# Pairing edge-feature products in a graph network kernel, and counting one-hots for the index fetches

**Trace summary.** The page is one execution under the profiler, slowest core; times in us unless marked ns, Lnnn a source line. Parts: engine busy times, 40 slices in busy tenths (PEclk is TensorE's granted clock), DMA queues, the critical chain, the costliest instruction groups (busy, mean ns, idle before and its releaser), DMA issues.

```text
span 14395.8 us, 171565 instructions
## 1 busy us (share of the span) xinstructions
PE 9577.6 (67%) x42643; PEld 8939.0 (62%) x42644; DVE 5771.2 (40%) x11242; ACT 962.0 (7%) x2759; POOL 10275.4 (71%) x9743
## 2 busy tenths in 40 slices
PE   3899898577777577677677777677777444444442
PEld 3777777566766576676566666666666444444442
DVE  2333333345445344444433333333333433333334
ACT  1111111000000000000000000000000000000000
POOL 4777762677776577777377777577777688888885
PEclk5555555555555555555555555555555555555555
DMA  5333332222222122222122222222222344444444
GB/s 139 75 75 74 72 72 43 48 53 49 50 52 49 36 55 55 50 49 51 40 54 53 53 53 53 49 53 53 53 53 52 61 71 70 70 70 70 70 70 114
DMA packets 950565, 876.75 MB, mean 61 GB/s; under 512 B 565875, under 2 KB 686785, under 8 KB 946363
## 3 DMA queue, kind: packets, MB, share of 16 engines
q0 software_dynamic: 492512, 429.29, 19.6%
q1 hardware_dynamic: 457947, 446.47, 10.8%
HBM read 779.88 MB, written 95.10 MB: 61 GB/s over the span
## 4 chain that ended last, share of the span: by engine, by line
POOL 57%; issue 19%; PE 16%; DVE 3%; DMA 3%; SPq 0%; POOLq 0%; ACT 0%; DVEq 0%; ACTq 0%
POOL ring L533 31%; POOL sums L551 15%; POOL linN L533 8%; PE acc L807 6%; PE acc L746 6%; POOL hN L533 3%; DMA sums<-ring,idxb 2%; PE acc L808 1%; PE acc L721 1%; DMA relrow<-rel_d 1%; PE acc L714 0%; DVE accS L1279 0%; DMA big<-sums 0%; PE acc L737 0%; PE acc L733 0%
## 5 line engine op out<-in xcount | busy, mean ns | idle before, releaser
L533 POOL DMA_INDIRECT ring<-tabS,idxb x3232 | 3049.5, 944 | 1250.9 <-issue 984.4
L533 POOL DMA_INDIRECT ring<-tab,idxb x2496 | 2373.2, 951 | 1393.4 <-issue 754.9
L551 POOL DMA_INDIRECT sums<-ring,idxb x1616 | 2519.1, 1559 | 604.9 <-issue 440.2
L1136 DVE TENSOR_TENSOR hot<-sm,relC 128x1024 f32<-128x1024 f32 x1010 | 1236.3, 1224 | 3428.9 <-PE acc L761 2502.4
L757 PE MATMUL acc<-ring,hot 128*128 128x65 f32 x6464 | 1482.9, 421 | 1203.4 <-DMA ring<-tabS,idxb 1203.4
L757 PEld LDWEIGHTS acc<-ring,hot 128*128 128x128 f32 x6464 | 1408.8, 330 | 1278.7 <-issue 1278.7
L533 POOL DMA_INDIRECT linN<-tab,idxb x1776 | 1737.2, 978 | 541.3 <-issue 541.3
L746 PEld LDWEIGHTS acc<-msg,hot 128*128 128x128 f32 x9696 | 1994.9, 321 | 167.0 <-issue 166.7
L746 PE MATMUL acc<-msg,hot 128*128 128x68 f32 (+1 forms) x9696 | 2015.5, 408 | 121.7 <-DVE msg L1266 111.8
L812 PE MATMUL acc<-dstN,hot 128*128 x6464 | 1447.4, 423 | 515.6 <-DVE hot L1130 513.7
L880 PE MATMUL acc<-dstN,hot 128*128 x3232 | 741.4, 424 | 1570.5 <-DVE hot L1130 1570.5
(11 more groups left out here) (239 smaller groups left out, 6245.1 us busy)
## 6 DMA issues: line engine op xcount, KB each, us to landing
relrow<-rel_d SPq DMA_DIRECT2D x808, 256.0 KB
ring<-keyR_d SPq DMA_DIRECT2D x202, 512.0 KB, 4.8
efs<-eft_dram SPq DMA_DIRECT2D x202, 256.0 KB
ring<-tabS,idxb POOLq DMA_INDIRECT x3232
ring<-tab,idxb POOLq DMA_INDIRECT x2496
linN<-tab,idxb POOLq DMA_INDIRECT x1776
sums<-ring,idxb POOLq DMA_INDIRECT x1616, 3.2
sums<-linN SPq DMA_DIRECT2D x16, 1568.0 KB, 17.4
```

The lines of the kernel that those rows point to most:

```text
L533: pool.indirect_dma_start(slot(kind, j)[:, r, :], None, table, bass.IndirectOffsetOnAxis(ap=idxb[:, j, r:r + 1], axis=0)).then_inc(g_row[j ...
L551: pool.indirect_dma_start(sums_d[j * CH + r], bass.IndirectOffsetOnAxis(ap=idxb[:, j, r:r + 1], axis=0), sums_out[:, j, r * D:(r + 1) * D] ...
L1136: V.tensor_tensor(hot[:, j % 2, :].rearrange("p (s n) -> p s n", n=P), iotaS.unsqueeze(1).to_broadcast([P, CH, P]), relC[:, ds(k0, CH)].un ...
```

**Starting point.**

| | before |
|---|---|
| median time | 14405.71 us |
| profiled execution, its own time | 14397.7 us |
| its span | 14395.8 us |
| PE busy | 9577.6 us (67%) |
| VectorE (DVE) busy | 5771.2 us (40%) |
| ScalarE (ACT) busy | 962.0 us (7%) |
| GpSimd (POOL) busy | 10275.4 us (71%) |
| chain that ended last | POOL 57%, issue 19%, PE 16%, DVE 3%, DMA 3% |
| granted TensorE clock, mean | 0.51 |

**Computes.**

```python
h_src, h_dst = nfeats[src], nfeats[dst]
z_att = concatenate([h_src, h_dst, efeats], -1)
e = leaky_relu(z_att @ W_attn + b_attn, 0.01)[:, 0]
m = concatenate([h_src, efeats], -1) @ W_ne          # 64 + 64 -> 64
ex = exp(e - segment_max(e, dst)[dst])
alpha = ex / segment_sum(ex, dst)[dst]
z = segment_sum(alpha[:, None] * m, dst)
out = relu(concatenate([nfeats, z], -1) @ W_out)
```

**Patch.** Two things change. First, the feature tiles of steps 2q and 2q+1 are stacked: ScalarE copies the even one to partitions 0 to 63 and the odd one to 64 to 127 of `efP`, which is the second half of the buffer `hot` (the ef pass uses only its first half for bf16 one-hots while it scores). One matmul of 128 rows then multiplies both with the block-diagonal `rhsE`, 130 columns; the 3 bf16 columns of the four steps of a bank lie behind them. As the message stage writes fp32 one-hots over all of `hot`, the copies of a super-step now wait for `acc_free` of the one before. Second, the fetch of a `relrow` slot waits for the count of one-hots that DVE has made, and not for the scores of a chunk (ef) or for PE's score products (dot).

```diff
         efs = sb("efs", [P, 2, CH, P])
-        ef = efs[0:D, :, :, :]
         efR = efs[D:P, :, :, :]
+        efP = hot[:, :, CH * P // 2:CH * P].rearrange("p a (s e) -> p a s e", e=P)
...
-        rhsE = sb("rhsE", [D, 65])
+        rhsE = sb("rhsE", [P, 2, 65])
...
-                (rhsE[:, 0:D], w_ne[D:2 * D, :]), (rhsE[:, D:D + 1], w_attn[2 * D:3 * D, :]),
+                (rhsE[0:D, 0, 0:D], w_ne[D:2 * D, :]), (rhsE[0:D, 0, D:D + 1], w_attn[2 * D:3 * D, :]),
+                (rhsE[D:P, 1, 0:D], w_ne[D:2 * D, :]), (rhsE[D:P, 1, D:D + 1], w_attn[2 * D:3 * D, :]),
...
-            dots = Tally()
+            hots = Tally(2 * SCH)
...
                 def load_edges(m, j):
 
-                    if kind == "dot":
-                        sp.wait_ge(d_rdy, m + (dots.v - 1))
-                    else:
-                        sp.wait_ge(r_dve, m + (base["r_dve"] - 1))
+                    sp.wait_ge(hot_rdy, (m - j) * 2 + (hots.v + j - 1 if j > 1 else hots.v - SCH + j - 1))
                     hold(sp)
                     sp.dma_start(relrow[:, j % 2, :],
...
                         for r in range(CH):
-                            ins = A.copy(ef[:, j % 2, r, :], efRF[:, j % 2, ds(at[r], P)])
+                            side = slice(D * (r % 2), D * (r % 2) + D)
+                            ins = A.copy(efP[side, j % 2, r // 2, :], efRF[:, j % 2, ds(at[r], P)])
                         ins.then_inc(ef_rdy, 1)
 
                     def super_step(s, chunks):
+                        a.wait_ge(acc_free, t_af.next())
+                        hold(a)
                         if kind == "ef":
                             for j in range(chunks):
                                 spread(s * SUPER + j * CH, j)
                         if kind == "dot":
 
-                            a.wait_ge(acc_free, t_af.next())
-                            hold(a)
...
                                     pe.wait_ge(d_free, t_df.next())
+                                    if kind == "ef":
+                                        for q in range(grp // 2):
+                                            T.matmul(acc[:, g, q * 2 * ROWS:(q + 1) * 2 * ROWS],
+                                                     efP[:, j, g * (grp // 2) + q, :],
+                                                     rhsE[:, :, :].rearrange("p a w -> p (a w)"),
+                                                     start=True, stop=True)
                                     for r in range(grp):
                                         st = g * grp + r
                                         o = at[st]
                                         if kind == "ef":
-                                            d = acc[:, g, r * AC:(r + 1) * AC]
-                                            T.matmul(d[:, 0:65], ef[:, j, st, :], rhsE[:, :], start=True, stop=True)
-                                            ins = T.matmul(d[:, 65:68], hotB[:, j, st * P:(st + 1) * P],
+                                            c = grp * ROWS + 3 * r
+                                            ins = T.matmul(acc[:, g, c:c + 3], hotB[:, j, st * P:(st + 1) * P],
                                                            dstB[:, ds(o * 2, 3)], start=True, stop=True)
...
+            V.memset(rhsE[:, :, :], 0.0)
...
-                        d = acc[:, g, 0:4 * AC].rearrange("p (s c) -> p s c", c=AC)
-                        V.tensor_tensor(big[:, k * 65:(k + 4) * 65].rearrange("p (s w) -> p s w", w=65),
-                                        d[:, :, 0:65], slot(kind, j)[:, 4 * g:4 * g + 4, :], ALU.add)
-                        V.tensor_reduce(S[:, 1, k:k + 4], d[:, :, 65:68], X, ALU.add).then_inc(d_free, 1)
+                        V.tensor_tensor(big[:, k * 65:(k + 4) * 65], acc[:, g, 0:4 * ROWS],
+                                        slot(kind, j)[:, 4 * g:4 * g + 4, :].rearrange("p s w -> p (s w)"), ALU.add)
+                        V.tensor_reduce(S[:, 1, k:k + 4], acc[:, g, 4 * ROWS:4 * AC].rearrange("p (s c) -> p s c", c=3),
+                                        X, ALU.add).then_inc(d_free, 1)
```

More of the change, by code:

```diff
@@ L288, in gnn @@
         o_done = sem("o_done")
-        W_LOADS = 22
+        W_LOADS = 24
         LINKS = {1: 19, 4: 26}
@@ L472, in _ @@
                 free["b_free"].next(CHUNKS)
-                dots.next({"ef": 2, "dot": 1, "spline": 0}[kind] * CHUNKS)
+                hots.next(2 * CHUNKS)
             sp.wait_ge(k_room, 1)
@@ L636, in super_step @@
                                      Mx[:, 0:heads, :].rearrange("p h e -> p (h e)"), ACT.Exp).then_inc(e_rdy, 1)
-                    with loop(a, SUPERS - 1, [(t_tr, pairs), (t_e, 1), (t_f, 1)]
-                              + ([(t_af, 1)] + [(t, CH * 16) for t in rows] if kind == "dot" else
+                    with loop(a, SUPERS - 1, [(t_tr, pairs), (t_e, 1), (t_f, 1), (t_af, 1)]
+                              + ([(t, CH * 16) for t in rows] if kind == "dot" else
                                  [(t, SCH // 2 * 16) for t in efT] + [(t_rd, SCH)])) as s:
@@ L643, in _ @@
                 if li == 0:
-                    t_af.next(SUPERS)
                     for j in range(SLOTS):
@@ L682, in _ @@
         def _(pe):
-            t_hot, t_msg, t_df, t_s, t_tc, t_mr, t_ms, t_e, t_fr, t_acc = (Tally() for _ in range(10))
+            t_hot = Tally(2 * SCH)
+            t_msg, t_df, t_s, t_tc, t_mr, t_ms, t_e, t_fr, t_acc = (Tally() for _ in range(9))
             n_tmp, n_xT, n_ev = Tally(), Tally(), Tally()
@@ L1036, in _ @@
             link(V.tensor_copy(iotaS, iotaF[:, :]))
-            for s, k in ((d_free, 2), (b_free, 2), (ef_rdy, 2), (acc_free, 1), (p_ev, 1),
+            for s, k in ((d_free, 2), (b_free, 2), (ef_rdy, 2), (acc_free, 1), (p_ev, 1), (hot_rdy, 2 * SCH),
                          (r_dve, SLOTS), (r_act, SLOTS)):
```

**Effect.** Faster: a run takes 1.1% less time than it did.

The changed kernel takes 14238.64 us (median; 14236.27 to 14262.18), the kernel before 14402.92 us in the same comparison. The ratio is 0.9888, with a 95% interval of 0.987 to 0.9905: faster by 1.1%, or some 164 us.

What follows compares the result with a forecast made beforehand. The prediction took PE to pace edge-feature scoring before, and gathers after. 69 us of standing plus 83 us of tail make 152 us; 14405.7 - 155 gives 14250 us, range 14220 to 14310.

Steps and rivals of the forecast that it cites:

- The bound: Edge-feature pass: PE paces scoring at 0.73 us a step, gathers stand still for slots; the pass should turn gather-bound.
- The price of the paired product: Edge-feature scoring on PE: 130 columns estimated at 0.55 us, so two steps fall from 1.46 to about 0.8 us.
- What it is worth: Edge-feature pass: 69 us of standing gathers plus 83 us of tail, sum 152 us.
- the standing of the gathers: Edge-feature pass: GpSimd's gathers stood still 68.6 us waiting for slots that scoring frees; 69 us should go.
- the tail: Edge-feature pass: the 172.6 us it ran on after its last gather should fall by 83 us to about 90.
- The dot passes: The two dot passes: they keep their gather pace and gain perhaps 2 us each in their tails.
- The copies that now wait for the accumulator: Edge-feature pass: feature copies wait for the accumulator, adding 2 us to each super-step, less than the gathers let through.

**Why the prediction was right in its sum, and wrong about what the step's cost was.**

**The main cause.** A step is 128 edges, 8 steps are a chunk, and 16 chunks a super-step; four steps of scoring products make a bank. Scoring in the edge-feature pass was bound by PE before, and its cost fell below what the gathers of GpSimd allow. That PE paced it is shown by the order of its products: the kernel before with the new fetch waits took 14406.63 us, and 14243.64 us when the four fp32 products of each bank were issued ahead of its four small bf16 ones, a bank then taking 2.10 us in place of 2.93. That the gathers pace it now is shown by leaving half of those of this pass out: the changed kernel took 13879.97 us in place of 14238.64 us (a super-step 132.5 us in place of 155.4), while the kernel before kept its 168.7 us a super-step.

What sufficed for this is that PE's products stopped turning between 64 and 128 rows at every step. With fp32 products of the old width, one for each step, still in turn with the bf16 ones but over 128 rows, a step took 0.53 us in place of 0.73, and the kernel 14240.66 us: the whole gain, with no pairing. Of the 1.75 us that a bank lost in the changed kernel (2.93 to 1.18 us) some 0.8 us are this; the rest came with the halved number of wide products and with the small ones in a row, and was not needed. Whether that rest alone would have been enough was not run. The Trainium skill, in "TensorEngine Tiling (Array Packing)", section "Key Properties", says that changing the tiling mode drains TensorE. The Trainium skill, in "TensorEngine Tiling (Array Packing)", section "Available Configurations", lists tiles of 64 rows and tiles of 128 rows as different configurations. The traces are in line with this, though none shows a drain itself: in the kernel before, the load of the small product's weights starts with that product, 0.61 us behind the start of the product ahead of it, and with 128 rows everywhere it starts 0.22 us before its product.

**The bound (right).** The prediction said that PE paces scoring before, that the gathers of GpSimd then stood still for slots, and that the pass would turn gather-bound. The 68.6 us of standing are gone entirely.

**The price of the paired product (its size was off, harmlessly).** It was put at 0.55 us, between fp32 products of 68 and of 192 columns, with 0.12 us for each small product; so two steps at 0.8 us and a chunk at 3.4 us of PE time. Two steps take 0.59 us and a chunk 2.35 us: the two wide products of a bank 0.59 and 0.43 us, 0.51 us each on average, and the four small ones only 0.15 us together, since their weight loads run under the products ahead. The prediction carried 0.12 us for each small product over from a stream in which most of that was the turn. It missed that the saving has two parts: of the 1.75 us that a bank of four steps lost, 0.83 us came off already when the old products were only grouped by kind. And chunks still come 3.3 to 3.8 us apart, as other waits took over. The error did not reach the time, because PE is no longer what paces the pass.

**What it is worth (right, by two terms that miss in opposite ways).** The forecast was 69 us for the standing of the gathers plus 83 us for the tail, the time that the pass ran on behind its last gather. The tail fell from 172.6 to 73.4 us, 99 us. The stretch from the first gather to the last shrank from 2092.2 to 2033.2 us, only 59 us: of the 68.6 us of standing some 5 us were the 0.3 us that lie between any two gathers (16 waits), and the gathers themselves took 1540.7 us in place of 1536.3. The pass began 2 us later, and ended 156 us earlier: 99 + 59 - 2. That the two errors, 16 us one way and 10 us the other, offset each other is luck. The medians differ by 164 us; in the three other kernels here that reach the same time with all gathers made, the pass ended 157 to 164 us earlier.

**The dot passes (2 us each expected; the traces show about as much).** With the fetch waits alone the kernel took 14406.63 us against 14405.08, a ratio of 0.999 to 1.0009, which is 14 us to either side and cannot tell 4 us. The profiles tell a little more: in four executions with the new waits and gathers of 944 ns the first dot pass took 2259.7 to 2260.8 us and the second 2201.4 to 2202.9; in the two with the old waits it was 2262.7 and 2262.8, and 2203.4 and 2205.8. The profiled execution of the changed kernel, with gathers of 947 ns, took 2262.0 and 2209.6 us and does not show it. With the fetch waits alone the last super-step of each dot pass did get 6 to 8 us shorter, but the stretch up to it got 4 to 7 us longer, as the gathers of a pass went more slowly (2056 to 2059 us from first to last, against 2054 to 2055). Whether the earlier fetches do that to the gathers was not tested. With the paired products the same waits were worth some 19 us, between two comparisons whose intervals overlap: without them a chunk of scoring took 5.0 us and the kernel 14257.88 us.

**The copies that now wait for the accumulator (about right).** PE stood 8.55 us before the first product of a super-step in place of 5.18, so 3.4 us, where 2 were forecast. It lies beside the gathers, and shows once, in the last super-step.

**What stays open.** By how much PE may slow again before the pass turns back was to be measured by issuing every paired product twice. That took no longer on PE, since the granted clock rose to 0.87 in scoring. But the two kernels without pairing answer part of it: with 4.2 to 4.3 us of PE's products a chunk in place of 2.35 they took 14243.64 and 14240.66 us, so this much costs nothing that the times show. Where between 4.3 us and the 5.9 us of the kernel before the pass turns back was not measured.

**What to carry to other kernels.**

In a stream of small matmuls look at whether neighbouring ones use the same number of rows: here a turn between 64 and 128 rows and back cost 0.20 us of a 0.73 us step when all products were given 128 rows, and 0.28 us by the grouped order, and zero rows in the weights, or issuing products of one kind together, removed it without changing the arithmetic. Before cutting an engine's work, compute what the next engine allows in the same stage: here 128 gathers take 161 us of a 174 us super-step, so anything beyond 13 us saved on PE in each was bound to be hidden, the last one apart, and the simplest reordering was worth as much as the larger rewrite.

**What the runs showed of the hardware.**

- A weight load ran ahead of its product when all products had 128 rows, also from fp32 to bf16 (0.22 us ahead), and not at a turn between 64 and 128 rows. A stream of 64-row products alone does as well as one of 128-row ones: the records of the second to fourth product start 0.21 us apart, 0.43 us a product, as for the messages; with the turn behind them four took 1.90 us.
- An fp32 product of 130 columns costs little more than one of 65: 0.59 us for the first of a bank and 0.43 us for the second, against 0.43 us, all at a granted clock of 0.50. One of 192 columns took 0.69 us.
- More work can cost nothing. With each paired product issued twice the granted clock in scoring rose from 0.50 (1.2 GHz) to 0.87 on average, with 1.00 (2.4 GHz) from 1095 to 1110 us, and four products with their small ones took 1.10 us where two had taken 1.18 us. The Trainium skill, in "TensorE: Matmul & The Clock Gate", section "What's actually happening", says that "the default state is throttled, and activity releases the throttle"; these rows agree.
- The same gather took a median of 944 ns in one execution and 947 ns in another. Over 8080 gathers that is an estimated 24 us, as much as the 22 us by which this execution was longer than the others of its kernel, and more than several of the effects looked for.
